# Weighing the values of four heads in one burst of column-tiled matmuls instead of two

## The chip, the cores and the metric

The kernel runs on one core of a Trainium2 chip. The metric is device time in microseconds (us) of one execution. Three runs of the kernel before took 994.80, 985.71 and 992.41 us: median 992.41.

## The reference, cut to what matters

Four sequences of 512 tokens with 512 channels go through one transformer layer. The attention part has 32 heads of 16 channels, with a bias that grows with the distance and a causal mask:

```
q, k, v = split(layernorm(x) @ w_attn + b_attn)        # 32 heads of 16
scores  = q k^T / 16 + slope_h * (key - query)         # -inf where key > query
attn    = softmax(scores)                              # over keys
x       = x + (attn v) @ w_proj + b_proj
x       = x + (silu(n @ w_gate^T) * (n @ w_up^T)) @ w_down^T     # n = layernorm(x)
```

Everything is float32 to the outside. The change concerns `attn v`.

## The kernel before, in words

The instruction streams of the engines are written out by hand. Each engine runs its own list in order, and semaphores (`wait_ge`) tie the lists together. Attention for all four sequences comes first (a hardware loop over `b`, 0 to 3), then the feed-forward part for all four. Only attention is touched.

In attention the heads are handled in eight groups of four, `c` = 0 to 7, here called stages; `i` = 0 to 3 is the head in the group, h = 4c + i. TensorE makes the scores of a head twice:

- `scores(h)` (lines 869 and 871): queries on partitions, in three units in banks 0, 1 and 2 of PSUM. VectorE reads each unit with a maximum over blocks (`block_maxima`, line 687). TensorE may write a unit of the next head only when VectorE has read that of the last (semaphore `s_maxed`). This is done two groups ahead, for head 4(c+2)+i, so there is none in stages 6 and 7.
- `shifted_scores(h)` (lines 895 and 897): keys on partitions, with the row maximum subtracted, in three units in banks 3, 4 and 5. ScalarE reads each unit with the exponential (`exponentials`, line 553) and writes the probabilities to a ring `pt` of six heads. TensorE may write a unit only when ScalarE has read the last head's (`exp_done`).

The maxima of a group go: VectorE (`row_maxima`, lines 694 to 697), a transposition on TensorE (`transpose_maxima`, line 879), a copy by VectorE (`copy_maxima`, line 703), two DMAs issued by ScalarE (`place_maxima`, line 577), whose landing the next group's first shifted scores wait for.

`weigh_values(c, parts)` (line 913) multiplies the probabilities of the four heads of a group by their values. For each block `t` of 128 keys there are four matmuls, one for each head, each on 32 of the array's 128 columns, so that the four stand side by side. They are float32, and each leaves two records in the trace. The widths are 512, 384, 256 and 128 columns for t = 0 to 3. All sum up in bank 6. At their end `pv_done` lets ScalarE copy bank 6 out (`copy_pv`, line 561), and lets `exponentials(4c+2)` of the next stage write over the ring. The copy is stored, loaded back by groups, divided by the sums (`divide`, line 716) and split in two parts (`attention_hi`, `attention_lo`).

In stages 0 to 2 TensorE also makes some query and key projections between heads (`project_between`; line 989 in the trace, of which ScalarE and VectorE take parts: lines 518, 665, 525). SyncE's queue stores and loads them.

Of the kernel before, what the change touches and what calls it, by code (L numbers as in the profile page):

```python
# [71 lines left out]
def dve_reads(n):  # L72

    return sum(kind in BY_DVE for kind, _ in TILES[:n + 1])
# [46 lines left out]
def rounds(b, per, k=0):  # L121

    return (b + 1) * per + k
# [57 lines left out]
def attention(nc, x_d, wqkv_d, bqkv_d, wproj_d, bproj_d, qx_d, kx_d, tokens_dram, bank, ident, minus_half, fT_hi, fT_lo,  # L183
# [15 lines left out]
    with ExitStack() as ctx:  # L199
# [600 lines left out]
        def _(pe):  # L800
# [42 lines left out]
            with pe.Fori(0, B) as b:  # L843
# [11 lines left out]
                def scores(h):  # L855

                    c, s = h // 4, h // 4 % SLOTS
                    if h == 0:
                        pe.wait_ge(k_rows_in, 16)

                        pe.wait_ge(dve_read, rounds(b - 1, DVE_READS, dve_reads(TILE_AT["K", 0])))
                    if h % 4 == 0:
                        pe.wait_ge(stacked[s], stacked_count(b, c))
                    for k, tiles in enumerate(S_TILES):
                        pe.wait_ge(s_maxed, rounds(b, UNITS, 3 * h + k - 2))
                        at = 0
                        for t in tiles:
                            n = (t + 1) * P
                            pe.matmul(bank[k][:, at:at + n], q_st[0:K_MAX, s, h % 4, t * P:(t + 1) * P],  # L869
                                      k_st[0:K_MAX, s, h % 4, 0:n], start=True, stop=False)  # L870
                            last = pe.matmul(bank[k][:, at + n - P:at + n], identb[:, :], mask_qk[:, :],  # L871
                                             start=False, stop=True)
                            at += n
                        last.then_inc(s_done, 1)

                def transpose_maxima(c):
                    out = free(b, "M", c)
                    wait_apart(pe, apart["pe"], m_ready, rounds(b, NQ, c + 1))
                    pe.transpose(out[0:2 * 4 * TT, 0:P // 2].bitcast(BF16),
                                 mparts[:, :, :].rearrange("p a n -> p (a n)"), identb[:, :]).then_inc(tile_done, 1)  # L880

                def shifted_scores(h):

                    c, s = h // 4, h // 4 % SLOTS
                    if h == 0:
                        pe.wait_ge(act_read, rounds(b, ACT_READS, act_reads(TILE_AT["V", TT - 1])))
                        pe.wait_ge(dve_read, rounds(b, DVE_READS, dve_reads(TILE_AT["V", TT - 1])))
                    if h % 4 == 0:
                        pe.wait_ge(m_placed[c % 2], rounds(b, NQ // 2 * 32, (c // 2 + 1) * 32))
                    for k, tiles in enumerate(T_TILES):  # L890
                        pe.wait_ge(exp_done, rounds(b, UNITS, 3 * h + k - 2))
                        at = 0
                        for t in tiles:
                            n = S - t * P
                            pe.matmul(bank[3 + k][:, at:at + n], k_st[0:K_EXP, s, h % 4, t * P:(t + 1) * P],  # L895
                                      q_st[0:K_EXP, s, h % 4, t * P:S], start=True, stop=False)
                            last = pe.matmul(bank[3 + k][:, at:at + P], identb[:, :], mask_kq[:, :],  # L897
                                             start=False, stop=True)
                            at += n
                        last.then_inc(t_done, 1)  # L900

                def weigh_values(c, parts=(0, 1, 2, 3)):

                    if c == 0:
                        pe.wait_ge(dve_read, rounds(b, DVE_READS, dve_reads(TILE_AT["Q", 2])))
                    if parts[0] == 0:
                        pe.wait_ge(exp_done, rounds(b, UNITS, QU * (c + 1)))
                        pe.wait_ge(pv_copied, rounds(b, NQ, c))
                    for t in parts:
                        at = (0, 4 * P, 8 * P, 7 * P)[t]  # L910
                        n = S - t * P
                        for j in range(4):
                            last = pe.matmul(bank[6][32 * j:32 * j + 32, t * P:S], v_nat[:, t, 4 * c + j, :],  # L913
                                             pt[:, (4 * c + j) % PT_RING, at:at + n], start=(t == 0), stop=(t == TT - 1))
                    if parts[-1] == TT - 1:
                        last.then_inc(pv_done, 1)

                def project_between(h):

                    if h == 0:  # L920
                        pe.wait_ge(pv_copied, rounds(b, NQ, 0))
                    if h in BETWEEN:
                        c, g, half = BETWEEN[h]
                        project(b, c, g, half)
# [27 lines left out]
                for c in range(NQ):  # L952
                    for i in range(4):
                        shifted_scores(4 * c + i)
                        if c + 2 < NQ:
                            scores(4 * (c + 2) + i)
                        if i == 1 and c + 1 < NQ:
                            transpose_maxima(c + 1)
                        if i == 0 and c >= 1:
                            weigh_values(c - 1, (0,))  # L960
                        if i == 1 and c >= 1:
                            weigh_values(c - 1, (1, 2, 3))
                        if c <= 2:
                            project_between(4 * c + i)

# [328 lines left out]
```

## Time and profile before

| | before |
|---|---|
| runs, us | 994.80, 985.71, 992.41 (median 992.41) |
| profiled execution | 989.81 us, span 988.0 us |
| TensorE matmul busy | 907.5 us (92%) |
| TensorE weight load busy | 640.1 us (65%) |
| VectorE busy | 489.9 us (50%) |
| ScalarE busy | 351.6 us (36%) |
| line 913, 1024 matmul records | 85.1 us |
| mean granted TensorE clock | 0.969 |

Busy time of PE is time in which at least one matmul record is open; the records overlap. In the rows, PE is TensorE's matmul, PEld its weight load (which runs ahead of the matmul it belongs to and carries its waits), DVE is VectorE, ACT is ScalarE, ACTq its DMA issues. `x6` behind a row means that six instructions of a kind are merged in it. The brackets at a row's end tell how long the engine had been idle and what released it.

### The profile page before, as it was taken

The numbers are of one execution on the slowest core, as the hardware profiler recorded it, in microseconds if no ns is written. First come the engines' busy times: TensorE is split into PE (matmuls) and PEld (weight loads), VectorE is DVE, ScalarE is ACT, GpSimd is POOL, SyncE is SP. The second block draws the span as 40 slices with busy tenths as digits, with TensorE's granted clock in tenths as the row PEclk, the third lists the DMA queues.
The fourth block names the chain that finished last, engine by engine and source line by source line (L and its number), as shares of the span: only waits on it lengthen the run. The fifth ranks groups of instructions, "written<-read, shape, count | busy, mean of one in ns | idle before, by whom it ended". The sixth has DMA issues, their size and how long they took to land. (4 is left out here: it accounts for less than half of the span.)

```text
span 988.0 us, 16728 instructions
## 1 busy us (share of the span) xinstructions
PE 907.5 (92%) x5624; PEld 640.1 (65%) x5624; DVE 489.9 (50%) x953; ACT 351.6 (36%) x697; POOL 81.0 (8%) x85
## 2 busy tenths in 40 slices
PE   2799989899887999898999897999999999999998
PEld 2555547666445665456665465888888878887886
DVE  6357656567655567664666754444322232232223
ACT  3225564145571146561254653332211121121111
POOL 3001002000002000011010030000000000000000
PEclk9899999999999999999998997999999999999999
DMA  6664525554336354337544248420300030003001
GB/s 239 193 215 141 172 79 182 168 179 155 120 120 203 122 175 151 103 124 236 174 141 142 87 143 283 182 88 1 128 0 1 1 127 0 0 0 127 0 0 42
DMA packets 70284, 117.27 MB, mean 119 GB/s; under 512 B 11621, under 2 KB 37914, under 8 KB 70117
## 3 DMA queue, kind: packets, MB, share of 16 engines
q1 hardware_dynamic: 68149, 115.92, 36.0%
q8 instruction: 45, 0.74, 0.3%
q10 hardware_dynamic: 2048, 0.27, 0.2%
q14 instruction: 42, 0.34, 0.1%
HBM read 72.15 MB, written 48.99 MB: 123 GB/s over the span
## 5 line engine op out<-in xcount | busy, mean ns | idle before, releaser
L687 DVE TENSOR_REDUCE bm<-bank 128x3 f32<-128x384 f32 (+1 forms) x384 | 205.3, 595 | 98.9 <-PE bank L871 98.5
L553 ACT ACTIVATE pt<-bank 128x512 f32<-128x512 f32 (+1 forms) x384 | 174.8, 538 | 118.8 <-PE bank L897 111.1
L989 PE MATMUL bank<-fT_hi,wgu_hi 128*128 128x512 f32 x352 | 139.3, 396 | 8.7 <-DVE wgu_lo L1149 6.6
L895 PE MATMUL bank<-q_st,k_st 101*128 101x512 bf16 (+3 forms) x512 | 122.4, 310 | 21.8 <-ACT pt L553 9.9
L1177 DVE TENSOR_TENSOR gu<-bank,silu 128x512 f32<-128x512 f32 x44 | 30.4, 692 | 219.2 <-issue 130.5
L989 PE MATMUL bank<-fT_lo,wgu_hi 128*128 128x512 f32 x352 | 138.8, 394 | 0.0
L989 PE MATMUL bank<-fT_hi,wgu_lo 128*128 128x512 f32 x352 | 138.2, 393 | 0.0
L869 PE MATMUL bank<-k_st,q_st 97*128 97x512 bf16 (+3 forms) x512 | 121.3, 305 | 9.6 <-DMA q_st<-slopes_dram 4.7
L895 PEld LDWEIGHTS bank<-q_st,k_st 101*128 101x128 bf16 x512 | 51.0, 100 | 103.4 <-ACT pt L553 42.8
L871 PE MATMUL bank<-mask_qk,identb 128*128 128x128 bf16 x512 | 97.2, 222 | 0.0
L897 PE MATMUL bank<-mask_kq,identb 128*128 128x128 bf16 x512 | 95.7, 224 | 0.0
L869 PEld LDWEIGHTS bank<-k_st,q_st 97*128 97x128 bf16 x512 | 49.9, 99 | 57.4 <-DVE bm L687 27.3
L913 PE MATMUL bank<-pt,v_nat 128*32 128x512 f32 (+3 forms) x1024 | 85.1, 452 | 0.0
L989 PEld LDWEIGHTS bank<-fT_hi,wgu_hi 128*128 128x128 f32 x352 | 66.7, 190 | 25.4 <-issue 10.4
L1120 ACT ACTIVATE silu<-bank 128x512 f32<-128x512 f32 x44 | 26.4, 600 | 158.3 <-PE bank L989 158.2
L989 PEld LDWEIGHTS bank<-fT_hi,wgu_lo 128*128 128x128 f32 x352 | 66.8, 190 | 14.7
L989 PEld LDWEIGHTS bank<-fT_lo,wgu_hi 128*128 128x128 f32 x352 | 66.8, 190 | 13.9
L1125 ACT CAST gu_hi<-gu 128x512 fp32r<-128x512 f32 x44 | 27.3, 620 | 125.7 <-DVE gu L1177 125.7
L1240 PE MATMUL bank<-wd_lo,gu_hi 128*128 128x512 f32 x176 | 70.1, 398 | 0.0
L1240 PE MATMUL bank<-wd_hi,gu_hi 128*128 128x512 f32 x176 | 69.7, 396 | 0.0
L1240 PE MATMUL bank<-wd_hi,gu_lo 128*128 128x512 f32 x176 | 69.0, 392 | 0.0
L989 PE MATMUL bank<-fT_hi,wqkv_hi 128*128 128x512 f32 x136 | 60.1, 442 | 6.0 <-DVE fT_lo L642 6.0
(91 smaller groups left out, 1196.0 us busy)
## 6 DMA issues: line engine op xcount, KB each, us to landing
stack_dram<-part SPq DMA_DIRECT2D x34, 384.0 KB, 2.6
q_st<-stack_dram SPq DMA_DIRECT2D x34, 384.0 KB
k_st<-stack_dram SPq DMA_DIRECT2D x34, 384.0 KB
stack_dram<-part SPq DMA_DIRECT2D x34, 256.0 KB, 2.9
pv_dram<-weighed SPq DMA_DIRECT2D x32, 256.0 KB, 3.0
weighed<-pv_dram SPq DMA_DIRECT2D x24, 256.0 KB
stack_dram<-part SPq DMA_DIRECT2D x34, 128.0 KB, 2.9
xt<-tokens_dram SPq DMA_DIRECT2D x16, 256.0 KB, 3.4
```

The source lines that it names most:

```text
L553: act.activation(pt[:, h % PT_RING, COL0[k]:COL0[k] + WIDE[k]], bank[3 + k][:, 0:WIDE[k]], ACT.Exp, scale=1.0 / HD).then_inc(exp_done, 1)
L687: dve.tensor_reduce(bm[:, h % 4, BM_AT[k]:BM_AT[k] + BM_N[k]], bank[k][:, 0:BM_N[k] * P].rearrange("p (n q) -> p n q", q=P), AX.X, ALU.max ...
L869: pe.matmul(bank[k][:, at:at + n], q_st[0:K_MAX, s, h % 4, t * P:(t + 1) * P], k_st[0:K_MAX, s, h % 4, 0:n], start=True, stop=False)
L871: last = pe.matmul(bank[k][:, at + n - P:at + n], identb[:, :], mask_qk[:, :], start=False, stop=True)
L895: pe.matmul(bank[3 + k][:, at:at + n], k_st[0:K_EXP, s, h % 4, t * P:(t + 1) * P], q_st[0:K_EXP, s, h % 4, t * P:S], start=True, stop=False)
L897: last = pe.matmul(bank[3 + k][:, at:at + P], identb[:, :], mask_kq[:, :], start=False, stop=True)
L913: last = pe.matmul(bank[6][32 * j:32 * j + 32, t * P:S], v_nat[:, t, 4 * c + j, :], pt[:, (4 * c + j) % PT_RING, at:at + n], start=(t == 0 ...
L989: last = pe.matmul(out[:, :], a, c, start=(start and i == 0), stop=(stop and i == len(passes) - 1))
L1120: act.activation(silu[:, f % 2, :], bank[4 + 2 * (f % 2)][:, :], ACT.Silu).then_inc(silu_done, 1)
L1125: act.copy(gu_hi[:, f % 2, :], gu[:, f % 2, :]).then_inc(gu_hi_done, 1)
L1177: dve.tensor_tensor(gu[:, f % 2, :], bank[5 + 2 * (f % 2)][:, :], silu[:, f % 2, :], ALU.mult).then_inc(gu_done, 1)
L1240: last = pe.matmul(bank[t][:, :], a[:, f % 2, cols], w[:, f, :], start=(f == 0 and i == 0), stop=(f == FT - 1 and i == 2))
```

## The change

In stages 1 to 7 the call that weighed block t = 0 behind the first head's scores (i = 0) is gone, and the call behind the second head's (i = 1) takes all four blocks.

```diff
--- before.py
+++ after.py
@@ -956,10 +956,8 @@
                             scores(4 * (c + 2) + i)
                         if i == 1 and c + 1 < NQ:
                             transpose_maxima(c + 1)
-                        if i == 0 and c >= 1:
-                            weigh_values(c - 1, (0,))
                         if i == 1 and c >= 1:
-                            weigh_values(c - 1, (1, 2, 3))
+                            weigh_values(c - 1)
                         if c <= 2:
                             project_between(4 * c + i)
 
```

TensorE's list in stage 1 before, from the end of the first head's scores to the second head's shifted scores (L869 and L871 are scores, L913 the values, L895 and L897 shifted scores):

```order
L869 MATMUL bank2<-k_st,q_st 128x256
L871 MATMUL bank2<-mask_qk,identb 128x128
L905 REGISTER_ALU
L913 MATMUL bank6<-pt,v_nat 32x512 [waits pv_copied,exp_done,dve_read]
L913 MATMUL bank6<-pt,v_nat 32x512 x3
L895 MATMUL bank3<-q_st,k_st 128x512 [waits exp_done]
L897 MATMUL bank3<-mask_kq,identb 128x128
```

In the changed kernel the three middle rows are gone from there, and the shifted scores follow the scores directly. The second place is behind the second head's scores, first before and then in the changed kernel (L879 is the transposition of the maxima):

```order
L871 MATMUL bank2<-mask_qk,identb 128x128
L818 REGISTER_ALU
L819 REGISTER_ALU [waits act_read]
L130 REGISTER_ALU [waits dve_read]
L879 MATMUL bank7<-identb,mparts 32x128 [waits m_ready]
L913 MATMUL bank6<-pt,v_nat 32x384 [waits dve_read]
L913 MATMUL bank6<-pt,v_nat 32x384 x3
L913 MATMUL bank6<-pt,v_nat 32x256 x4
```

```order
L871 MATMUL bank2<-mask_qk,identb 128x128
L818 REGISTER_ALU
L819 REGISTER_ALU [waits act_read]
L130 REGISTER_ALU [waits dve_read]
L879 MATMUL bank7<-identb,mparts 32x128 [waits m_ready]
L905 REGISTER_ALU
L913 MATMUL bank6<-pt,v_nat 32x512 [waits pv_copied,exp_done,dve_read]
L913 MATMUL bank6<-pt,v_nat 32x512 x3
L913 MATMUL bank6<-pt,v_nat 32x384 x4
L913 MATMUL bank6<-pt,v_nat 32x256 x4
L913 MATMUL bank6<-pt,v_nat 32x128 x4
```

The four matmuls of width 512 now stand behind the transposition of the maxima, together with the others and with the waits they had. The lists of the other engines are the same.

## Rows read from the trace of the kernel before

**Rows 1.** The page, busy time of the engines.
```profile
PE 907.5 (92%) x5624; PEld 640.1 (65%) x5624; DVE 489.9 (50%) x953; ACT 351.6 (36%) x697; POOL 81.0 (8%) x85
```

**Rows 2.** Windows, attention: stretch, length, busy of each engine, clock, DMA share, GB/s.
```profile
0.00:585.00 585.00, 517.98 (x3916) 323.04 (x3917) 361.67 (x738) 267.31 (x553) 72.33 (x75) 0.96 0.49 157
```

**Rows 3.** Windows of two stages, second sequence: c=2 and c=6.
```profile
232.97:245.00 12.03, 12.02 (x111) 7.47 (x110) 8.84 (x20) 6.98 (x15) 1.16 (x1) 1.00 0.26 91
...
277.65:287.09 9.44, 7.78 (x68) 3.32 (x66) 3.68 (x9) 6.90 (x17) 0.00 (x0) 0.85 0.27 90
```

**Rows 4.** Waits of the weight loads: us in total, times, longest.
```profile
PEld bank L895 <- ACT pt L553: 42.8, 86, 1.5
...
PEld bank L869 <- DVE bm L687: 27.3, 75, 1.7
...
PEld bank L895 <- DMA q_st<-mt: 13.2, 9, 1.8
```

**Rows 5.** Timeline of PE, sequence 1, c=4: start us, us, instruction.
```profile
253.14 0.22 PE L871 MATMUL bank<-mask_qk,identb 128*128 128x128 bf16 x1
253.29 1.06 PE L913 MATMUL bank<-pt,v_nat 128*32 128x512 f32 x8
254.28 0.39 PE L895 MATMUL bank<-q_st,k_st 101*128 101x512 bf16 x1
...
255.08 0.38 PE L869 MATMUL bank<-k_st,q_st 97*128 97x512 bf16 x1
...
255.58 0.22 PE L869 MATMUL bank<-k_st,q_st 97*128 97x128 bf16 x1
...
255.97 1.51 PE L913 MATMUL bank<-pt,v_nat 128*32 128x384 f32 x24
```

**Rows 6.** Timeline of PE, sequence 1, the last group's single burst.
```profile
292.73 2.36 PE L913 MATMUL bank<-pt,v_nat 128*32 128x512 f32 x32
```

**Rows 7.** Timelines of DVE and PEld, sequence 0, c=2.
```profile
92.06 0.75 DVE L665 SCALAR_TENSOR_TENSOR rest<-bank,bias_qkv,part 128x512 f32<-128x512 f32 x1 [1.60 <-ACT part L518]
...
93.52 1.62 DVE L687 TENSOR_REDUCE bm<-bank 128x4 f32<-128x512 f32 x3
...
95.20 0.10 PEld L869 LDWEIGHTS bank<-k_st,q_st 97*128 97x128 bf16 x1 [0.35 <-DVE bm L687]
```

**Rows 8.** Timelines of PEld and ACT's queue, sequence 1, c=3 to the start of c=4.
```profile
244.61 0.10 PEld L869 LDWEIGHTS bank<-k_st,q_st 97*128 97x128 bf16 x1 [0.29 <-DVE bm L687]
...
246.23 1.15 ACTq L577 DMA_DIRECT2D q_st<-mt  x2
...
248.71 0.10 PEld L895 LDWEIGHTS bank<-q_st,k_st 101*128 101x128 bf16 x1 [0.37 <-ACT pt L553]
...
251.55 0.10 PEld L895 LDWEIGHTS bank<-q_st,k_st 101*128 101x128 bf16 x1 [1.60 <-DMA q_st<-mt]
```

**Rows 9.** Timeline of DVE, sequence 1, c=4, the first head's blocks.
```profile
252.88 1.62 DVE L687 TENSOR_REDUCE bm<-bank 128x4 f32<-128x512 f32 x3 [0.36 <-PE bank L871]
```

**Rows 10.** Timelines of DVE and PEld, stalls behind c=4, sequences 1 and 2.
```profile
259.86 0.76 DVE L716 TENSOR_TENSOR weighed<-weighed 128x256 f32<-128x256 f32 x2 [2.57 <-DMA weighed<-pv_dram]
...
263.63 0.10 PEld L895 LDWEIGHTS bank<-q_st,k_st 101*128 101x128 bf16 x1 [1.19 <-DMA q_st<-mt]
...
408.16 0.10 PEld L869 LDWEIGHTS bank<-k_st,q_st 97*128 97x128 bf16 x1 [1.72 <-DVE bm L687]
```

**Rows 11.** Timelines of DVE and PE, sequence 3, c=5.
```profile
552.74 1.62 DVE L687 TENSOR_REDUCE bm<-bank 128x4 f32<-128x512 f32 x3
...
554.47 0.22 PE L869 MATMUL bank<-k_st,q_st 97*128 97x128 bf16 x1
```

**Rows 12.** Timelines of ACT and PE, sequence 1, c=6.
```profile
273.96 2.66 ACT L553 ACTIVATE pt<-bank 128x512 f32<-128x512 f32 x6
...
277.38 0.27 PE L895 MATMUL bank<-q_st,k_st 101*128 101x256 bf16 x1
...
279.59 1.36 ACT L553 ACTIVATE pt<-bank 128x512 f32<-128x512 f32 x3 [0.98 <-PE bank L897]
```

## The prediction, made before the changed kernel was run

> **What bounds the kernel now.** I read the page first: TensorE is busy 907.5 of 988.0 us, VectorE 490, ScalarE 352 [rows 1]. The change touches attention alone, which ends near 585 us of the span; there TensorE is busy 518.0 of 585.0 us [rows 2]. So attention holds 67 us in which TensorE stands, and whether a saving or a loss on TensorE is felt depends on where these stalls lie. The windows by stage say it for the second sequence: stage c=2 has TensorE busy 12.02 of 12.03 us, c=6 7.78 of 9.44 [rows 3]. The list of waits gives the causes: the weight load of shifted scores waits 42.8 us for exponentials and 13.2 us for the DMA that places the maxima, that of scores 27.3 us for block maxima [rows 4]. The timeline then shows each stage's chain.
>
> **The price of the move itself.** Nothing is added or removed: 4 matmuls (8 records) of 128x512 leave the place behind the first head's scores and join 12 (24 records) behind the second head's, in stages c=1 to 7 of 4 sequences, so 28 times.
> - What the small burst costs where TensorE is never late [rows 5]: it starts at 253.29 and the next matmul at 254.28, 0.99 us. Its own start is 0.15 behind the last mask matmul (253.14), where two matmuls of such a kind otherwise follow at about 0.06; 0.1 more. About 1.1 us go from that place.
> - What it costs in its new place: the last group's values are already weighed in one burst of 32 records, 2.36 us, against 1.51 us for 24 records [rows 5, 6]. That is 0.85 us. The transposition of maxima ahead of it runs in the narrow form already, so no new entry is paid.
> - So a merge saves 1.1 - 0.85 = about 0.25 us where TensorE alone sets the pace, 28 x 0.25 = 7 us if it did so everywhere (rival 1). The gap of 0.15 at the burst's start is part of that price. The Trainium skill (TensorEngine Tiling (Array Packing), Key Properties) says that a change of tiling mode drains the engine, so fewer changes are a gain; by that rule the trace agrees as far as the gap goes.
>
> What decides is whether the 1.1 us were on the path. If a VectorE or ScalarE wait follows them directly, removing them gains nothing, and the 0.85 us are added behind it.
>
> **Stage by stage** (one head's shifted scores take 0.80 us, 254.28 to 255.08, and its scores as long; VectorE reads a head's three units in 1.62 us, ScalarE in 1.36 us [rows 5, 9, 12]).
> - *c=1 and 2.* In sequence 0, c=2, VectorE first takes the Q/K remainder, the row maxima and their parts, and only from 93.52 to 95.14 the blocks of the stage's first head. The second head's scores stand for it: the third unit's weights load at 95.20, after 0.35 of idle and 0.06 behind VectorE's end [rows 7]. Without the small burst they would come no sooner. The same third unit starts 0.04 to 0.06 behind VectorE in all 8 cases of c=1 and 2. So 0 is gained and 0.85 added, and what follows (shifted scores, projections, next stage) has nearly no stall. VectorE's late work of the next stage hangs on a projection that TensorE finishes, so it shifts along. Two small DMA gaps (0.2 us each) absorb some: 8 x 0.85 - 0.4 = **+6.4 us**. Ends: -2 (all 8 merges save 0.25, if VectorE's part turns out earlier) and +6.8.
> - *c=3.* Again the third unit waits for VectorE (0.29 us of idle at 244.61 [rows 8]), so +0.85 behind it. But there are stalls behind: at the fourth head's shifted scores 0.37 (and 0.25 half a us before), because the ScalarE queue is held by two DMA issues (246.23, 1.15 us) before the third head's exponentials, and at c=4's first head 1.60 for the placed maxima [rows 8]. Those DMAs hang on the second head's maxima, which don't move. 0.85 fits into 2.0 us: **0**, at worst +3.4.
> - *c=4.* VectorE ends at 254.50, the third unit starts at 255.58 [rows 5, 9]: here the second head can come 1.03 us sooner. The maxima go out earlier by as much, and the stall of c=5's first head for them (1.19 us of idle [rows 10]) shrinks, unless VectorE's wait for the DMA of the first group's values holds (2.57 at 259.86, and 1.72 behind it in sequence 2 [rows 10]). The DMA's landing is shared with bulk transfers, so I take half: 3 x -0.5 and 0 in sequence 2: **-1.5 us**. Ends: -4.1 (all four whole) and +3.4 (nothing, and 0.85 exposed).
> - *c=5.* VectorE ends at 554.36 and the third unit starts at 554.47 [rows 11]: 0.11 us to spare, in sequence 0 the same, none in sequence 2 and all in sequence 1. The 0.85 goes into stalls at the fourth head like those of c=3: +0.1 three times, -0.7 once: **-0.4 us**.
> - *c=6 and 7.* No scores, the exponentials set the pace. ScalarE ends the first head's at 276.62 and the third unit starts at 277.38: 0.70 is gained, 0.85 added behind it, where ScalarE already stands 0.98 for the burst (279.59) [rows 12] and has hardly a pause until c=7's first head. So +0.15, 8 times: **+1.2 us**. Lower end -0.25 each, upper end +0.85 each.
>
> **Sum.** 6.4 + 0 - 1.5 - 0.4 + 1.2 = +5.7 us on the profiled execution's 989.8 us (span 988.0): **995.5 us**. The runs of before have the median 992.4 and reach from 985.7 to 994.8, so the profiled one is 2.6 us below it; I don't add that, as it is inside the spread. The granted clock is 1.00 in c=2 and 0.85 in c=6, where TensorE stood before [rows 3]: 0.15 of 9.44 us at the lower of its two levels, a loss of 1.4 us where TensorE is full. One such stage more or fewer in each sequence is +-6 us, which goes into the range.
>
> **Rivals.**
> 1. *TensorE sets the pace all through*, and 28 entries into the narrow form fewer are a plain gain. For it: 92% busy, and stages with 12.02 of 12.03. Against it: the gaps right ahead of the moved burst's new place in c=1 to 3. All 28 merges give 0.25: 982.8 us; with the stalls at the fourth head partly filled, 980.
> 2. *Nothing is absorbed*: the two bursts' separation was a free filling everywhere, and the burst of 2.36 us holds up ScalarE, whose third head's exponentials wait for its end (the ring of six probability buffers), and the copy of the sums. Mechanism: the small burst sat in a wait in all stages, and behind the long one ScalarE and VectorE have run dry, so each of 28 costs 0.85: +23.8, 1013.6 us. It decides for slower once 15 of 28 stages are charged whole (15 x 0.85 = 12.8 us, 1% above the median of before); I charge 8. For it: ScalarE's idle time before the third head (0.98 at c=6). Against it: 2 us of stall behind it in c=3 and the slack in c=4.
> 3. *The clock.* The stalls of c=3 and c=4 shrink, so one stage fewer per sequence with a lowered clock, 4 x 1.4 less: the forecast falls to 990; or one more: 1001.
>
> **Numbers.** Chances: my stage account 0.62 (989 to 1003), rival 1 0.13 (978 to 987), rival 2 0.15 (1003 to 1014), rival 3 beyond the account's range 0.10, to either side. The time is that of the likeliest, 995.5. The range 984 to 1006 leaves out most of rival 2 and the low half of rival 1. A measurement of this kernel tells about 1% from no change, 9.9 us. Faster by over 1% (below 982.5): half of rival 1 and little else, 0.07. Slower by over 1% (above 1002.3): rival 2, and the upper edge of the account and the clock, 0.21. Within: 0.72.
>
> **What will show it.** Right: in c=1 to 3 the second head's third scores unit still starts 0.05 us behind VectorE's reduction, with two or three gaps of 0.2 to 0.3 us instead of one or two; the period of c=1 and 2 grows from 12.2 by 0.8 us; c=3's and c=4's stay or shrink; the stalls for the placed maxima are shorter by about 0.8 in c=3; a merged burst is 2.36 us. Wrong: if c=1 and 2 keep their period, then something behind was late all along; if c=4 to 7 grow by 0.8 each, rival 2; if ScalarE's copy of the weighed values comes later and VectorE's waits for the groups' DMA grow beyond 3 us, the DMA chain that I took as moving along has become a bound of its own.

## The result

The changed kernel takes 1005.58 us (median of 10 runs, 1000.46 to 1012.04), the kernel before, run beside it, 991.74 us (10 runs, 984.36 to 995.16). The ratio is 1.0157, with a 95% interval of 1.0118 to 1.0196: slower by 1.6%. The profiled execution took 1005.05 us. (The comparisons leave disturbed executions out, so that a ratio below can differ from the quotient of the medians; the profiles of alight and blight are of such executions.)

The page of the kernel after, its span and its busy times, to be read against [rows 1]:

```profile
span 1003.3 us, 16728 instructions
...
PE 904.8 (90%) x5624; PEld 644.7 (64%) x5624; DVE 491.0 (49%) x953; ACT 350.3 (35%) x697; POOL 81.2 (8%) x85
```

The same instructions, 2.7 us less of TensorE work, and a span 15.3 us longer: what is lost is lost in stalls. The windows (stretch, length, busy of each engine, clock, DMA share, GB/s) put them in attention, which now ends near 600 us instead of 585:

```profile
0.00:600.00 600.00, 516.91 (x3923) 329.43 (x3924) 361.98 (x738) 266.77 (x554) 73.20 (x75) 0.96 0.48 153
```

TensorE does 516.9 us of work in 600.0 here, against 518.0 in 585.0 [rows 2], at the same granted clock of 0.96. The waits of the weight loads of the kernel after (us in total, times, longest) say for whom it stands:

```profile
PEld bank L869 <- DVE bm L687: 48.2, 113, 1.8
...
PEld bank L913 <- issue: 34.5, 138, 0.7
...
PEld bank L895 <- ACT pt L553: 17.1, 51, 0.4
PEld bank L869 <- issue: 17.0, 19, 5.1
...
PEld bank L895 <- DMA q_st<-mt: 9.3, 10, 1.5
```

Against [rows 4]: the wait of scores for VectorE's block maxima grew from 27.3 to 48.2 us, since the small burst that had filled it is gone. The waits of shifted scores for exponentials and for the placed maxima fell, from 42.8 to 17.1 and from 13.2 to 9.3. The total of waits is no price, since each is filled or opened by what stands beside it. The price is read stage by stage. Here is the time from the start of a stage's shifted scores to the start of the next stage's, summed over the four sequences (c=7 and c=0 are left out: from the start of c=7 to the start of the next c=1 it takes 70 to 80 us in all kernels here but pad and bpad, and up to 6 us more or less from one sequence to the next):

| stages | before | after | difference | predicted |
|---|---|---|---|---|
| c=1 | 48.27 | 52.55 | +4.3 | +3.2 |
| c=2 | 49.94 | 55.75 | +5.8 (1.6 of it in one stage at the lower clock) | +3.2 |
| c=3 and 4 | 93.17 | 94.88 | +1.7 | -1.5 |
| c=5 | 40.46 | 41.26 | +0.8 | -0.4 |
| c=6 | 32.42 | 33.91 | +1.5 | +0.6 |
| c=1 to 6 | 264.3 | 278.4 | +14.1 | +5.1 |

The 14.1 us lie near the 13.8 us between the medians and make up most of the 15.3 us between the profiled spans. That they agree so well is in part luck: in m12 (experiment 1) these stages hold 11.9 us more than before, but its profiled span is 2.6 us longer only, as the work between the sequences took 9.6 us less. (For c=7 another 0.6 was predicted; it can't be told from the variation there.)

The differences of single stages also hold the clock, in both kernels. Here are the two slowest stages c=4, of the kernel before (fourth sequence) and of the changed one (second sequence), with a granted clock of 0.75 and 0.88:

```profile
537.00:550.39 13.39, 12.51 (x98) 6.58 (x99) 7.37 (x21) 6.22 (x14) 1.27 (x2) 0.75 0.48 139
```

```profile
258.01:271.90 13.89, 10.95 (x98) 6.31 (x98) 8.92 (x25) 6.71 (x15) 1.26 (x2) 0.88 0.52 161
```

Before, two of these 24 stages have such a clock (c=4 of the fourth sequence and c=5 of the second), in the changed kernel four (c=2 and c=4 of the fourth, c=4 of the second, c=5 of the third). At the full clock c=3 and c=4 together take 22.24, 23.16 and 23.04 us before and 22.89 and 23.29 after: 0.3 us more a sequence. Over the whole profiled execution the mean granted clock is 0.969 before and 0.972 after, so the changed kernel wasn't granted less in all.

**Stages 1 and 2.** Sequence 0, c=2 of the kernel after, timelines of DVE and PEld (start us, us, instruction, idle time before it and its releaser), for [rows 7]:

```profile
91.92 0.75 DVE L665 SCALAR_TENSOR_TENSOR rest<-bank,bias_qkv,part 128x512 f32<-128x512 f32 x1 [1.60 <-ACT part L518]
...
93.38 1.62 DVE L687 TENSOR_REDUCE bm<-bank 128x4 f32<-128x512 f32 x3
```

```profile
94.13 0.10 PEld L869 LDWEIGHTS bank<-k_st,q_st 97*128 97x128 bf16 x1 [1.23 <-DVE bm L687]
...
95.06 0.10 PEld L869 LDWEIGHTS bank<-k_st,q_st 97*128 97x128 bf16 x1 [0.35 <-DVE bm L687]
```

VectorE is where it was: 0.14 us earlier than in [rows 7]. The third unit starts 0.06 behind its end (93.38 + 1.62 = 95.00), as in the kernel before. The 1.1 us that were taken away ahead of it have become a stall of 1.23 us. Behind it the timeline of PE, of the kernel after and then of the same place of the kernel before:

```profile
95.45 0.22 PE L879 MATMUL bank<-identb,mparts 128*32 128x128 bf16 x1
95.65 0.64 PE L913 MATMUL bank<-pt,v_nat 128*32 128x512 f32 x4
...
97.94 0.39 PE L895 MATMUL bank<-q_st,k_st 101*128 101x512 bf16 x1
```

```profile
95.59 0.23 PE L879 MATMUL bank<-identb,mparts 128*32 128x128 bf16 x1
95.60 0.54 PE L913 MATMUL bank<-pt,v_nat 128*32 128x384 f32 x4
```

From the transposition to the next matmul behind the burst it is 97.94 - 95.45 = 2.49 us now. Before, that matmul (the third head's shifted scores) started at 97.05, so it was 1.46. The difference of 1.03 is all but a few hundredths of the growth of such a stage (12.07 to 13.14 in c=1, 12.48 to 13.53 in c=2). It has two parts: the burst itself, 2.29 against 1.45 (0.84), and a gap of 0.20 against 0.01 between transposition and burst (0.19). The first was in the sum. The second wasn't.

**Stages 3 and 4.** Sequence 1 of the kernel after, the first scores of c=4 (those of head 24, as scores run two stages ahead of the shifted ones):

```profile
260.60 0.10 PEld L869 LDWEIGHTS bank<-k_st,q_st 97*128 97x128 bf16 x1 [1.87 <-issue]
```

No such stall is there in the kernel before: its stage 4 waits 1.60 us for the placed maxima, ahead of its first head's shifted scores [rows 8], and then runs on. The stall has moved behind one head's shifted scores, and to another cause. SyncE's queue shows which (SPq: DMA issues of the queue, start and length); before and after, where stage 3 starts at 240.47 and at 247.24:

```profile
240.81 5.22 SPq L354 DMA_DIRECT2D stack_dram<-part  x6
...
246.29 0.46 SPq L363 DMA_DIRECT2D q_st<-stack_dram  x1
...
248.79 0.31 SPq L363 DMA_DIRECT2D k_st<-stack_dram  x1
```

```profile
246.56 6.22 SPq L354 DMA_DIRECT2D stack_dram<-part  x6
...
253.05 0.46 SPq L363 DMA_DIRECT2D q_st<-stack_dram  x1
...
256.80 0.31 SPq L363 DMA_DIRECT2D k_st<-stack_dram  x1
```

The load of the K parts (k_st) is issued 8.32 us into the stage before, 9.56 us after: 1.24 us later, though the load of the Q parts ahead of it keeps its place (5.82 and 5.81). What it waits for in its list is the landing of the K parts' stores.

### The profile page after: what moved, and what is told of

Read it like the earlier page. It is cut to its first block and busy times, and to the rows that moved or that the text cites. A ratio compares the mean times of both kernels' runs of the same rounds, so it can differ in the third digit from the quotient of the medians.

```text
span 1003.3 us, 16728 instructions
## 1 busy us (share of the span) xinstructions
PE 904.8 (90%) x5624; PEld 644.7 (64%) x5624; DVE 491.0 (49%) x953; ACT 350.3 (35%) x697; POOL 81.2 (8%) x85
## 5 line engine op out<-in xcount | busy, mean ns | idle before, releaser
L869 PE MATMUL bank<-k_st,q_st 97*128 97x512 bf16 (+3 forms) x512 | 124.7, 307 | 27.9 <-DVE bm L687 12.8
L895 PE MATMUL bank<-q_st,k_st 101*128 101x512 bf16 (+3 forms) x512 | 120.5, 307 | 16.2 <-ACT pt L553 7.9
L869 PEld LDWEIGHTS bank<-k_st,q_st 97*128 97x128 bf16 x512 | 49.6, 99 | 83.5 <-DVE bm L687 48.2
L871 PE MATMUL bank<-mask_qk,identb 128*128 128x128 bf16 x512 | 98.6, 222 | 0.0
L897 PE MATMUL bank<-mask_kq,identb 128*128 128x128 bf16 x512 | 95.2, 223 | 0.0
L895 PEld LDWEIGHTS bank<-q_st,k_st 101*128 101x128 bf16 x512 | 50.7, 99 | 68.7 <-issue 22.4
L913 PE MATMUL bank<-pt,v_nat 128*32 128x512 f32 (+3 forms) x1024 | 80.6, 456 | 0.1
L1123 ACT CAST gu_hi<-gu 128x512 fp32r<-128x512 f32 x44 | 27.3, 620 | 125.3 <-DVE gu L1175 125.3
L477 POOL TENSOR_TENSOR part<-rest,part 128x512 bf16<-128x512 f32 x34 | 39.4, 1158 | 324.6 <-ACT part L525 324.6
```

The lines of the kernel that those rows point to most:

```text
L477: pool.tensor_tensor(part[:, c, 2, :], rest[:, :], part[:, c, 1, :], ALU.subtract).then_inc(p3_done, 1)
L1123: act.copy(gu_hi[:, f % 2, :], gu[:, f % 2, :]).then_inc(gu_hi_done, 1)
```

## The experiments

In eight of them a table says how many of the four blocks are weighed behind the first head; the kernel before is the table with 1 in stages 1 to 7, the changed one has 0 there (so has the kernel of experiment 3):

```
if i == 0 and c >= 1 and FIRST[c]:
    weigh_values(c - 1, (0, 1, 2, 3)[:FIRST[c]])
if i == 1 and c >= 1 and FIRST[c] < 4:
    weigh_values(c - 1, (0, 1, 2, 3)[FIRST[c]:])
```

Stage times are those of the four sequences' profile, as in the table above. Single executions of one kernel lie over 2% apart (the kernel before: 979.5 to 1003.5), much of it outside these stages, so I read stage times first and totals second.

**1. Merged in stages 1 and 2 only** (m12).

```
+FIRST = (0, 0, 0, 1, 1, 1, 1, 1)
```

> One burst only in stages 1 and 2, two bursts as before in stages 3 to 7. Theory A (in stages 1 to 3 the small burst lay inside the wait for VectorE's block maxima, so moving it adds the longer burst behind): stages 1 and 2 last 13.1 and 13.5 us as in the changed kernel instead of 12.1 and 12.5, which is 8 x 1.06 = +8.5 us in all, ratio about 1.0085. Theory B (the long burst holds up ScalarE's exponentials and the copy of the weighed values wherever it stands, each of 28 merges costing the same half microsecond of the 14 measured): +4 us, ratio 1.004.

Measured: 1004.34 us (4 runs, 992.4 to 1008.27), ratio 1.0181 (1.0113 to 1.0250). c=1 takes 13.13 us four times (before 12.07). c=2 takes 13.53 twice and 15.2 twice. So the two stages carry 8 x 1.05 = 8.4 us, and in addition c=2 fell to the lower clock in two of four sequences. The total fits neither theory: its interval lies above the 1.0085 of A and the 1.004 of B, so that only the stages speak for A. They also speak against B, since 8 of the 28 merges already cost more than the 4 us that it gave them. The 15.2 us are seen in this kernel's windows, second sequence, c=2 (columns as above, the clock behind POOL):

```profile
237.10:239.10 2.00, 1.02 (x9) 0.50 (x8) 1.70 (x6) 1.98 (x6) 0.85 (x1) 1.00 0.41 125
239.10:241.10 2.00, 1.92 (x15) 0.69 (x17) 2.00 (x5) 0.23 (x1) 0.30 (x1) 0.88 0.00 0
241.10:243.10 2.00, 2.00 (x16) 0.73 (x12) 0.89 (x3) 0.00 (x0) 0.00 (x0) 0.50 0.04 8
```

and the corresponding window of the kernel before, fourth sequence:

```profile
515.13:517.13 2.00, 1.98 (x18) 0.66 (x10) 1.70 (x6) 1.67 (x4) 0.94 (x1) 1.00 0.82 221
```

Where the small burst stood, TensorE is busy 1.98 of 2.00 us; without it 1.02 of 2.00, and behind that stall the clock was granted at 0.88 and then 0.50, that is at 1.2 instead of 2.4 GHz, and the stage took 1.7 us longer. Not each such stall does it: the same window of the changed kernel's second sequence shows 1.02 of 2.00 as well and a clock of 1.00 throughout. Of stages c=2 that were merged, one of four was caught in the changed kernel, two of four here, none of four each in early, m2, pad and alight: 3 of 24. Of those with two bursts (before, m1, m3, m47, bpad, s12, blight, best) none of 32. That the stall brings the lower clock is likely by these counts, not shown; and a lower clock in c=2 isn't simply added, as it also comes in c=4 and c=5 of kernels with and without the change.

**2. Merged in stages 4 to 7 only** (m47).

```
+FIRST = (0, 1, 1, 1, 0, 0, 0, 0)
```

> One burst only in stages 4 to 7, two bursts as before in stages 1 to 3. Theory A: stages 1 and 2 keep 12.1 and 12.5 us, and what is left is stages 6 and 7 (+0.37 each) and whatever stages 3 to 5 do by themselves, +2 to +5 us, ratio 1.002 to 1.005. Stage 4's first scores then don't wait for the stacked loads, if that stall comes from the moved burst in stage 3. Theory B: 16 of 28 merges, +8 us, ratio 1.008.

Measured: 990.57 us (10 runs), ratio 1.0032 (0.9994 to 1.0071). 16 of the 28 merges cost at most 0.7%, and c=1 to 6 add up to 263.6 us (before 264.3). The 1.008 of theory B lies outside the interval. Stage 4 takes 11.69, 11.73, 11.13 and 11.60 us (before 10.97, 12.07, 11.71 and 13.39, the last at a lowered clock), so what the prediction gave it isn't there. c=6 takes 8.48 (8.11). What the long burst does there is seen at ScalarE, c=6 of the changed kernel's first sequence, against the 0.98 us of idle time in [rows 12]:

```profile
141.87 1.36 ACT L553 ACTIVATE pt<-bank 128x512 f32<-128x512 f32 x3 [2.12 <-PE bank L897]
```

**3. The merged burst with its waits issued earlier** (early). weigh_values begins with two waits (for the exponentials and for the copy of the sums), of which one reads a register. Before, they stood ahead of the small burst; with the merge they stand between transposition and burst. Here they are issued ahead of the second head's scores and left out at the burst:

```
                        shifted_scores(...)
+                        if i == 1 and c >= 1:
+                            pe.wait_ge(exp_done, rounds(b, UNITS, QU * c))
+                            pe.wait_ge(pv_copied, rounds(b, NQ, c - 1))
```

> The changed kernel, with the two waits that the merged burst carries (for the group's exponentials and for the copy of the group before) issued ahead of the second head's scores instead. Theory A says nothing of it. If the gap of 0.07 to 0.24 us between the transposition and the burst (0.01 before) is the time in which TensorE's queue works through the burst's register instruction and its waits, it shrinks by about 0.1 and the kernel gains up to 28 x 0.1 = 3 us on the changed one (+11 on before, ratio 1.011). If it is the narrow burst's own entry or its first weight load, it stays and the ratio stays at 1.014 to 1.016.

Measured: 999.29 us (4 runs, 994.89 to 1004.83), ratio 1.0125 (1.0053 to 1.0197). PE at the place shown above, c=2 of the first sequence:

```profile
96.64 0.23 PE L880 MATMUL bank<-identb,mparts 128*32 128x128 bf16 x1
96.65 2.37 PE L914 MATMUL bank<-pt,v_nat 128*32 128x512 f32 x32
98.95 0.39 PE L896 MATMUL bank<-q_st,k_st 101*128 101x512 bf16 x1
```

The gap is 0.01 instead of 0.20, and from transposition to the next matmul it takes 2.31 instead of 2.49. c=2 takes 13.34 us, which is 12.48 + 0.86, near the prediction's 0.85. c=1 takes 13.00 to 13.04 (a gap of 0.13 is left there, where the first group's burst keeps one more wait) and c=6 8.34. So this gap goes with the waits and the register instruction at the burst, and is 0.1 to 0.2 us of each merge. The stages add up to 276.4 us, 2.0 below the changed kernel, but 1.6 of that is the changed kernel's one c=2 at the lower clock. By the totals early (1.0053 to 1.0197) can't be told from the changed kernel. The prediction gave this kind of gap (0.15 at the small burst [rows 5]) to the entry into the narrow form. Beside it stood the rule of the Trainium skill (TensorEngine Tiling (Array Packing), Key Properties) that a change of tiling mode drains the engine. Two gaps have to be kept apart. The 0.20 of the changed kernel stands behind a transposition in the same narrow form, so it is no entry, and the row at 96.65 has it gone with the waits. The 0.15 of the small burst stands behind a mask matmul in the full form, and there moving the waits changes nothing. That is seen in best (experiment 12), which issues the small burst's waits ahead of the first head's scores, c=3 of the second sequence:

```profile
253.50 0.22 PE L872 MATMUL bank<-mask_qk,identb 128*128 128x128 bf16 x1
253.56 0.27 PE L870 MATMUL bank<-k_st,q_st 97*128 97x256 bf16 x1
253.67 0.22 PE L872 MATMUL bank<-mask_qk,identb 128*128 128x128 bf16 x1
253.82 1.06 PE L914 MATMUL bank<-pt,v_nat 128*32 128x512 f32 x8
```

The gap is 0.15 as in [rows 5], where the waits stood at the burst; a mask matmul followed by one in the full form has 0.06 (253.50 to 253.56). So the prediction's 0.1 us for an entry stands, and the trace agrees with the rule as far as these rows go.

**4. Two blocks first, two behind, in stages 1 and 2** (s12).

```
+FIRST = (0, 2, 2, 1, 1, 1, 1, 1)
```

> The kernel before, with more in the first burst instead of less: in stages 1 and 2 blocks 0 and 1 (widths 512 and 384, 1.63 us) behind the first head's scores and blocks 2 and 3 (0.64 us) behind the second head's. Theory A: the wait for VectorE in the second head's scores is 0.2 us in stage 1 and 0.4 to 0.65 in stage 2, and the larger first burst fills it: -0.2 and -0.45 per sequence, -2 to -3 us in all, ratio 0.997 to 0.998. Theory B: the place of the work doesn't matter, ratio 1.000, or above if the later maxima hold up something.

Measured: 987.30 us (12 runs), ratio 0.9995 (0.9954 to 1.0036). c=2 takes 12.03, 12.04 and 12.11 us (13.01 in sequence 0): the opposite move gives back 0.45 us in the stage where [rows 7] left a stall of 0.35 unfilled. c=1 takes 12.03, where -0.2 was expected: next to nothing, and no run shows why. The sum of the stages is 3.8 us lower (260.5), but only 0.9 of it lies in c=1 and c=2; most of the rest lies in c=4 and c=5, where the kernel before has one stage each at the lower clock. In the total there is nothing that the interval can tell.

**5 and 6. The reductions freed of what holds them up** (alight, blight). The Q/K remainder at the end of stages 0 to 2 is taken on 16 of its 512 columns, so the output isn't the reference's; alight is the changed kernel with that, blight the kernel before with that.

```
-                            remainder(b, (c + 1) % 2, 2 + (c + 1) // 2)
+                            remainder(b, (c + 1) % 2, 2 + (c + 1) // 2, 16)
```

> The changed kernel, with VectorE's Q/K remainder at the end of stages 0 to 2 computed on 16 of its 512 columns (the rest of the remainder is left out), so that VectorE comes to the block maxima of the next stage's first head about 0.65 us sooner. Theory A (the wait for VectorE in the second head's scores decides): stages 1 and 2 shrink by about 0.65 us each, from 13.13 and 13.53 to 12.5 and 12.9. Rival (TensorE's own work plus the burst's length decides, whatever VectorE does): they keep 13.1 and 13.5.

> The kernel before with the same shortened remainder (16 of 512 columns, the rest left out). Theory A: here only 0.2 us of stage 1 and 0.4 to 0.5 of stage 2 were waiting for VectorE, since the small burst filled the rest, so stage 1 goes from 12.08 to 11.9 and stage 2 from 12.48 to 12.0. With the run of the changed kernel in this form, the difference between two bursts and one falls from 1.05 us a stage to 0.6 in stage 1 and 0.9 in stage 2. Rival: the difference stays 1.05 in both.

Measured: c=1 and 2 take 12.63 and 12.97 us with one burst, 11.86 and 11.99 with two (medians; one c=2 took 12.69). The totals are 998.68 (ratio 1.0013, 0.9967 to 1.0058) and 992.26 (0.9963, 0.9924 to 1.0003), 10 runs each. DVE of alight, c=1 of the second sequence:

```profile
223.18 0.23 DVE L665 SCALAR_TENSOR_TENSOR rest<-bank,bias_qkv,part 128x16 f32<-128x16 f32 x1 [1.27 <-ACT part L518]
...
224.13 1.62 DVE L687 TENSOR_REDUCE bm<-bank 128x4 f32<-128x512 f32 x3
```

The remainder fell from 0.75 to 0.23 us, and the changed kernel's stages by 0.50 and 0.55, as much as VectorE was relieved. The stages of two bursts fell by 0.21 and 0.5. So the merge costs 0.77 and 0.98 where VectorE is earlier, against 1.05 and 1.05: the sign is as the theory says (the merge is dear because VectorE ends late), the size only in part. In both kernels the remainder was taken down by 0.52 us, while the small burst is 1.1 long, so a part of it still falls into a wait. Relieving VectorE didn't make blight faster in all: its c=3 and 4 take 97.6 us together (before 93.2), with the late load of experiments 7 to 11 in all four sequences.

**7 and 8. More instructions ahead of the stage** (pad, bpad). This tests a theory on the late load of the K parts. In the records of single DMA packets (they have no row in the views shown here), 45 packets of 16 KB carry instructions in the kernel before, one to about 250 of TensorE's 11248 records; in its stages 3 such a packet takes 0.88 to 0.96 us. In each stage 3 of the kernel before one starts at 7.8 us into the stage, just behind the last packet of the K parts' stores. In the changed kernel it starts at 6.9 to 7.4 us, ahead of that packet, and the last stores come 1.2 us later, at 8.8 to 9.0. Theory C: the position follows TensorE's place in its instruction list, and so instructions that do nothing can shift it.

```
+                for _ in range(64):
+                    pe.sem_inc(apart["pe"], 1)
```

in the changed kernel, and 24 of them in the kernel before, at the start of the loop over sequences.

> The changed kernel with 64 semaphore increments (of a semaphore that nobody waits for) at the start of TensorE's loop body, about 1 to 3 us per sequence by themselves, which move every later 16 KB packet of TensorE's code to an earlier place in the work. Theory C (in stage 3 that packet gets ahead of the last packets of the K parts' store, which delays the stacked loads and stalls stage 4's first scores): the packet no longer falls 6.9 to 7.35 us into stage 3, the second stacked load is issued at 8.3 us instead of 9.4, stage 4's first scores of head 24 start 12.1 us into stage 3 instead of 13.1. Rival (the store is late for another reason that comes with the merged burst): 9.4 and 13.1 stay.

> The kernel before with 24 such increments there, under 1 us per sequence. Theory C: the packet, at 7.8 us into stage 3 and just behind the K parts' store, comes about a microsecond earlier and gets ahead of its last packets; the second stacked load is then issued at 9.3 us instead of 8.3 and head 24's scores start at 13.0 instead of 12.1, with no burst changed, +1 us per sequence. Rival: 8.3 and 12.1 stay, as the bursts are those of before.

Measured: 1041.03 us (4 runs), ratio 1.0507 (1.0463 to 1.0551), and 1003.26 us (4 runs), ratio 1.0109 (1.0062 to 1.0155). The increments cost far more than expected: pad is 35 us above the changed kernel's median of 1005.58, some 9 us in a sequence for 64. TensorE's idle time at the head of the loop grew by about as much, from 3.1 to 5.4 us in the changed kernel's second to fourth sequences to 14.9 to 15.4. And they didn't do what they were for: in pad the packet starts at 6.35 us and the load is issued at 9.1 to 9.6; in bpad it stays at 7.8 and 8.3. Theory C missed in both. (In pad the packet moved, but to another place ahead of the last store, so pad doesn't speak against the order of packet and store as such.)

**9 to 11. One stage merged at a time** (m1, m2, m3), one run each. Theory D was that the late load is due to a longer stage 2.

```
+FIRST = (0, 0, 1, 1, 1, 1, 1, 1)    # m1
+FIRST = (0, 1, 0, 1, 1, 1, 1, 1)    # m2
+FIRST = (0, 1, 1, 0, 1, 1, 1, 1)    # m3
```

> One burst only in stage 1. Theory A: stage 1 lasts 13.1 us instead of 12.1, stage 2 12.5, the others as before, +1.05 us a sequence. Theory D (stages 3 and 4 are slow in the changed kernel because stage 2 in front of them is about a microsecond longer, which lets a 16 KB packet of code ahead of the K parts' store): stage 2 isn't longer here, so the second stacked load of stage 3 is issued 8.3 us into the stage and head 24's scores start at 12.1, stages 3 and 4 together last 22.5 to 23.2 us. Rival: any merged burst in front brings 9.4 and 13.1, and 24 us or more.

> One burst only in stage 2. Theory A: stage 2 lasts 13.5 us instead of 12.5, stage 1 12.1. Theory D: stages 3 and 4 then have the late stacked load (issue 9.2 to 9.6 us into stage 3, head 24's scores at 13.0 or later) and last 24 us or more together, where their own lists are those of before. Rival (their own merged bursts make them slow): 8.3, 12.1 and 23 us.

> One burst only in stage 3. The prediction's step for stage 3: the 0.85 us behind the second head's scores fit into the stalls at the fourth head and at stage 4's first head, so stages 3 and 4 together last as before, 22.5 to 23.2 us, with stage 4's first shifted scores still waiting for the placed maxima. Rival (nothing is absorbed): 0.85 to 1.0 us more, 23.5 to 24 us.

Measured (one time each, against a median of 992.6 of 17 runs of before, 979.5 to 1003.5):

| | us | c=1 | c=2 | c=3 and 4, mean | sum c=1 to 6 | K load issued |
|---|---|---|---|---|---|---|
| before | 992.6 | 12.07 | 12.48 | 23.29 | 264.3 | 8.3 |
| m1 | 1000.54 | 13.13 | 12.5 | 23.30 | 268.2 | 8.3 |
| m2 | 992.11 | 12.07 | 13.48 | 23.19 | 272.1 | 8.3 |
| m3 | 995.19 | 12.06 | 12.5 | 24.50 | 268.7 | 9.4 to 9.5 |
| after | 1005.58 | 13.14 | 13.53 | 23.72 | 278.4 | 9.4 to 9.6 |

m1 and m2: each merge costs 1.0 to 1.05 by itself, and none brings the late load, so theory D is false. (The sum of m2 also holds a c=5 of 12.53 us at a granted clock of 0.74, against 9.5 to 11.1 before.) m3: the merge of stage 3 alone brings it, in four of four sequences. PEld of m3, second sequence (stage 3 starts at 246.28; its lines stand one further on than those of the kernel before):

```profile
257.02 0.10 PEld L896 LDWEIGHTS bank<-q_st,k_st 101*128 101x128 bf16 x1 [0.59 <-DMA q_st<-mt]
...
259.52 0.10 PEld L870 LDWEIGHTS bank<-k_st,q_st 97*128 97x128 bf16 x1 [1.77 <-issue]
```

and its SyncE queue:

```profile
252.09 0.45 SPq L364 DMA_DIRECT2D q_st<-stack_dram  x1
255.80 0.31 SPq L364 DMA_DIRECT2D k_st<-stack_dram  x1
```

The reader sees both halves. The stall for the placed maxima is 0.59 us instead of 1.60 [rows 8]. Of the 1.01 us less, 0.67 were filled as the prediction had it: the stall begins 10.15 us into stage 3 instead of 9.48. The other 0.34 weren't: it ends at 10.74 instead of 11.08, so the maxima landed earlier, with the load of the K parts later. A stage 3 with two bursts and the late load shows this too. In m12, third sequence, the stall for the maxima is 0.97, where it is 1.6 to 1.8 in the kernel before, and scores stand as long as in m3:

```profile
399.09 0.10 PEld L896 LDWEIGHTS bank<-q_st,k_st 101*128 101x128 bf16 x1 [0.97 <-DMA q_st<-mt]
...
401.67 0.10 PEld L870 LDWEIGHTS bank<-k_st,q_st 97*128 97x128 bf16 x1 [1.86 <-issue]
```

In m3 the load of the K parts is issued 9.52 us into the stage instead of 8.32, and scores wait 1.77 us, where the kernel before runs through:

```profile
252.13 0.10 PEld L895 LDWEIGHTS bank<-q_st,k_st 101*128 101x128 bf16 x1
252.19 0.10 PEld L897 LDWEIGHTS bank<-mask_kq,identb 128*128 128x128 bf16 x1
252.39 0.10 PEld L869 LDWEIGHTS bank<-k_st,q_st 97*128 97x128 bf16 x1
```

Stages 3 and 4 together take 1.2 us more a sequence than before. In all kernels together, each stage 3 with the instruction packet at 7.7 us or later has the load at 8.2 to 8.4, each with it at 7.35 or earlier has it at 8.8 or later (8.8 to 10.0 in blight, elsewhere 9.1 to 9.6); there is no exception. With stage 3 merged the packet was early in all sequences of five kernels. Unmerged it was late in all of before, m47, m1, m2 and bpad, but early in two of four in m12, in one of four in s12 and best, and in blight's. So the merge in stage 3 is enough for it, but not needed, and what places the packet stays open.

**12. What the experiments point to** (best): stage 2 split in two and two, stage 3 as before, and the waits ahead of the first head's scores.

```
+FIRST = (0, 1, 2, 1, 1, 1, 1, 1)
...
+                        if i == 0 and c >= 1:
+                            pe.wait_ge(exp_done, rounds(b, UNITS, QU * c))
+                            pe.wait_ge(pv_copied, rounds(b, NQ, c - 1))
```

> Two bursts everywhere, in stage 2 with blocks 0 and 1 in the first; and the waits of the weighing (exponentials of the group, copy of the group before) issued ahead of the first head's scores instead of at the burst. Theory A: stage 2 goes from 12.48 to 12.0 us (the run with larger first bursts showed 12.03 where the clock was full), the waits save about 0.1 us at 28 places where TensorE is not waiting for VectorE anyway, perhaps 10 of them: -2 to -3 us in all, ratio 0.997; stages 3 and 4 as before unless the late stacked load shows, which would take 1 us a sequence back.

Measured: 992.89 us (12 runs), ratio 1.0024 (0.9978 to 1.0070). c=2 takes 12.0 to 12.2 us as meant. One sequence has the late load, and its stage 4 takes 15.3 us, part of it at the lower clock. The sum of the stages is 263.9 (before 264.3): what c=2 gives is spent again. The 0.997 that was expected lies just below the interval. No version tried beats the kernel before.

## Why the prediction was wrong

The forecast was 995.5 us, with no change of over 1% as the likeliest; the kernel takes 1005.58, which is 1.6% slower. That lies in the stated range only at its upper edge, in the part that was given to rival 2, and outside the 989 to 1003 of the stage account. The steps that failed are c=3, put at nothing, and c=4, put at a gain; c=1 and 2 were mis-sized. By the prediction's steps:

- *c=1 and 2, +6.4.* The mechanism was right: nothing gained ahead of VectorE's reductions, the merged burst behind them charged whole, the third unit 0.06 behind VectorE. The term was mis-sized. Each merge costs 1.05 (m12, m1), not 0.85; the missing 0.2 is the gap between transposition and burst, which the experiment with the earlier waits removes in c=2 (13.34) and halves in c=1 (13.02). The 0.4 us that two DMA gaps should have absorbed didn't come off. That makes 8.4; one c=2 at the lower clock took 1.6 more.
- *c=3, 0.* This step failed. "0.85 fits into 2.0 us" took the stall for the placed maxima as the stage's only limit. TensorE's work did reach 0.67 us into it, but behind one head's shifted scores stood a second transfer, the load of the K parts, which was issued 1.2 us later than before. m3 prices it: +1.2 a sequence over stages 3 and 4. The upper end of 3.4 us didn't hold it either (4 x 1.2 = 4.8). That the merge brings the late load is shown (four of four sequences in m3, none of four in before, m1, m2 and m47); by which way is not.
- *c=4, -1.5.* Failed as well. Stage 4 merged with stage 3 unmerged takes 11.1 to 11.7 us (m47), about what it did. With both merged, the two stages take 0.4 us more a sequence than before (0.3 at the full clock), against 1.2 in m3, so stage 4's merge may give back some of stage 3's; no run separates that. Together they were to bring -1.5 and brought +1.7, with the clock in it.
- *c=5, -0.4.* Measured +0.8 in all, but that is the clock: each kernel has one c=5 at a granted clock of 0.85 or 0.86, 11.12 us before and 12.33 after. The other three take 9.54, 10.13 and 9.66 before and 9.77, 9.31 and 9.86 after, -0.1 each, as predicted; that is less than they differ among themselves.
- *c=6, +0.15 each.* Direction right, size off: +0.37. ScalarE's idle time for the burst went from 0.98 to 2.12. 0.14 of the 0.37 is the gap again.
- *Rival 1* (TensorE sets the pace all through) fell: with 28 merges TensorE has 2.7 us less work and ends 14 later. *Rival 2* (nothing absorbed, 28 x 0.85) gave 1013.6 and falls by its mechanism: 16 of the 28 merges cost 0.3% (0 to 0.7%). Its price per merge was too low and its count too high. *Rival 3*, the clock: in the 24 stages of the table two had a lower clock before and four after, one of them in c=2, where I hadn't looked for it. Over the whole profiled executions the mean is 0.969 and 0.972, so it is hardly the cause of their difference. For the medians it isn't excluded as a part: the changed kernel's twelve executions have a mean of 0.970, the 59 of the kernel before that ran beside the experiments 0.974.
- *The granted clock and the chances.* The prediction took 1.4 us for a lowered stage from a window in which TensorE also stood; a full c=2 shows 1.6 to 1.7. That "slower by over 1%" had only 0.21 rests on the mis-sized and the failed steps: with c=1 and 2 at 8.4, c=3 and 4 at +1.7 and c=6 at +1.5, the same sum is 1001.4 from the profiled 989.8, and 1004.0 from the median of 992.4, which the prediction chose not to start from.

## What to carry to other kernels

In stages 1 and 2 the burst that ran while the engine would have waited anyway had cost nothing, and the longer burst behind that wait cost its whole growth: before work is gathered into one piece, see which piece stands inside a wait. Waits written at the head of a burst move with the burst, so ask what they stood behind and what they stand behind now. And a stall "big enough to absorb it" is only the first of the limits there: look for the transfers that land just after it, since they aren't bound to come where they came.

## What the hardware showed that was not expected

- Waits and a register instruction between two matmul groups in the same form go with gaps of 0.01 to 0.27 us from transposition to burst in stages 1 to 6 of the changed kernel, mostly 0.07 to 0.24. Issued one head's scores earlier, the gap is 0.01 in stages 2 to 6.
- The first narrow matmul behind one in the full form starts 0.15 us after it, with its waits there (before) or not (best, stages 2 and 3), where full ones follow each other after 0.06.
- Semaphore increments alone are no cheap filler on TensorE: 64 of them lengthened the changed kernel by 35.5 us in four sequences (1041.03 less 1005.58), or 0.14 us each, if all of it is theirs; 24 of them lengthened the kernel before by 12.6 us (1003.26 less 990.71), 0.13 each. What part they cost by themselves, and what part comes by something else at the head of the loop, isn't told apart.
- Packets of instructions stand among the data's in the DMA records: 16 KB take 0.88 to 0.96 us in the kernel before's stages 3, and where one comes ahead of the last small store on which a load waits, that load is issued 0.5 to 1.7 us later. Only the order is seen, in all stages 3 without exception; that the packet delays the store is inferred from it.
- The same stall (TensorE busy 1.02 of 2.00 us) was followed by a granted clock of 0.50 in some stages and of 1.00 in others.
- A small DMA landed earlier where a large load beside it was issued later: the maxima of stage 3 are sent 5.77 us into it in m12's second and third sequences alike, and stage 4, which waits for them, starts 11.37 and 10.46 us into it, with the load issued at 8.32 and 9.23.
